# Two-layer graph attention on one core: how the first graph's input, weights and projections are brought to TensorE

## The chip, the cores and the metric

The kernel runs on 1 core of a Trainium2 chip. The metric is device time in microseconds, lower is better; three runs of the kernel before have a median of 659.2 us (658.98 to 660.24). Engines are named as in the profile: PE (TensorE), with its weight loads PEld, DVE (VectorE), ACT (ScalarE), POOL (GpSimd) and SP (SyncE, whose queue starts the loads and stores here).

## The reference, cut to what matters

Sixteen independent graphs of 512 nodes with 256 features go through two attention layers, each with a residual sum and a layer norm. The head of the program, which is what the change touches, computes for the first graph the products of layer 0:

```python
Xw = X @ Wv + bv
sj = Xw @ aw[:d, 0];  si = Xw @ aw[d:, 0]
e = leaky_relu(sj[:, None, :] + si[:, :, None] + ab[0], negative_slope=0.2)
alpha = A * exp(e);  transition = alpha / (sum(alpha, -1) + 1e-12)
H = 0
for k in range(3):
    H = H + Xk @ Wk[k] + bk[k];  Xk = transition @ Xk     # Xk starts as X
x = layernorm(x + relu(H))                                # layer 0
x = layernorm(x + attention(x))                           # layer 1: q, k, v, exp, adj
```

## The kernel before, in words

Nodes lie on 128 partitions in T = 4 tiles, features in C = 2 chunks. Every operand of a product is split into a rounded part (`_hi`) and the rest (`_lo`), and a product is three passes of TensorE: hi by hi, hi by lo, lo by hi. Each engine runs its own hand-written list of instructions; the order of the work is the order of the code, with semaphores between the engines. `step(at)` is one step of a pipeline over graphs: in step k, layer 1 of graph k, layer 0 of graph k+1 and the first products of graph k+2 go on together. Two steps stand ahead of the loop: step -2, which has only the first products of graph 0, and step -1. The change lies in step -2 and in what stands ahead of it.

On SP's queue the first loads are `xt` (the first graph's transposed input, 512 KB), the weights of order 1 and 2 into `w_raw` (semaphore `w12_loaded`), `wv0`, `aw`, `bv0` and `ab` (semaphore `wa_loaded`, which needs all four), the weights of order 0 and the biases `bk0` (semaphore `w0_loaded`), the second graph's `xt`, and then what later steps need.

On DVE: `xt_hi` and `xt_lo` for the whole input, `w_hi` and `w_lo` for each chunk of the 512 columns of order 1 and 2, then six dot products (L747, wait on `wa_loaded`) that make the two score columns, `w_hi` and `w_lo` of the remaining 258 columns (order 0 and the scores, called w0s), five small instructions for `u0_bias` (L754 to L759) and two copies of ones (L764, L765, semaphore `ones_made`). Only behind these stand the results: `y2_lo_tile`, `u0_tile` (four, one for each node tile), `sj_slopes`.

On PE: `first_step` (L550) makes the 512 columns of node tiles 0 and 1 (12 matmuls, L432), the 258 columns w0s of all four tiles (24 matmuls, L434), the 512 columns of tile 2, `si_rows` (four transposes that spread the scores, L445), and the 512 columns of tile 3. `ahead_step` follows, which is step -1: products of graph 1, `layer1_weights` (L354), and the aggregation `ty2` (L386), which waits for `alpha_lo` tile by tile.

On ACT: the evacuations `xw_tile` (L643, L644: `xw1` and `y2_hi`) of tiles 0 and 1, which wait on `ones_made`, then the two exponentials of each tile, `exps` (L681, L686), with `xw_tile` of tiles 2 and 3 between the first and the second. DVE takes their maximum (`a_max`, L860), multiplies by the adjacency (`a_mul`, L867), and POOL splits the product (`alpha_split`: L1035, L1108). `e2` has two buffers, so the third exponential pair waits for the first `a_max`. The fourth tile is split by ACT (L710) and DVE (L730). POOL's list in these steps is `xt_split` of graph 1 (L1035, L1085: it starts when that input has landed), then `alpha_split` of graph 0. Accumulators lie in eight PSUM banks under hand-written names (`XW12`, `XW0S`, `SI` and others).

Of the kernel before, what the change touches and what calls it, by code (L numbers as in the profile page):

```python
# [3 lines left out]

def gnn_two_layer_kernel(nc, x, x_t, adj_t, w0_all, wv0, bv0, aw, ab, bk0, wq_bq, wk, wv_t,
# [12 lines left out]
    EPS = 1e-5  # L38
    FIRST_LOOPED, LAST_LOOPED = 2, B - 3
# [4 lines left out]
    with ctx:  # L44
# [123 lines left out]

# [6 lines left out]
        w12_hi_made, w0s_hi_made = sem("w12_hi_made"), sem("w0s_hi_made")  # L175
        w12_split, w0s_split = sem("w12_split"), sem("w0s_split")
# [37 lines left out]


# [70 lines left out]
        def _(sp):  # L286
            def load(dst, src, semaphore):
                sp.dma_start(dst, src).then_inc(semaphore, 16)
# [18 lines left out]
            load(w_raw[:, :, 2 * D:3 * D], w0_all[0].rearrange("(p c) n -> p c n", c=C), w0_loaded)  # L307
            load(bk0_rows, bk0.to_broadcast([P, 3 * D]), w0_loaded)
# [39 lines left out]
        def _(pe):  # L348
# [257 lines left out]
        def _(act):  # L606
            def step(at):
# [91 lines left out]
                if at.is_step(-2):  # L699
                    xw_tile(2)  # L700
                    xw_tile(3)
# [21 lines left out]
            act.wait_ge(ones_made, 2)  # L723
# [4 lines left out]
        def _(dve):  # L728
# [4 lines left out]
            dve.wait_ge(xt_loaded[0], 16)  # L733
            dve.tensor_copy(xt_hi[:, :, :], xt[:, 0, :, :]).then_inc(xt_hi_ready, T)
            dve.wait_ge(xt_hi_ready, T)
            split_lo(xt_lo[:, :, :], xt[:, 0, :, :], xt_hi[:, :, :]).then_inc(xt_lo_ready, T)
            dve.wait_ge(w12_loaded, 16 * 2)
            w12, w0s = slice(0, 2 * D), slice(2 * D, 2 * D + E)
            for c in range(C):
                dve.tensor_copy(w_hi[:, c, w12], w_raw[:, c, w12]).then_inc(w12_hi_made, 1)  # L740
                dve.wait_ge(w12_hi_made, c + 1)
                split_lo(w_lo[:, c, w12], w_raw[:, c, w12], w_hi[:, c, w12]).then_inc(w12_split, 1)
# [19 lines left out]

            dve.wait_ge(consts_made, 4)
            dve.tensor_copy(y2_hi[:, :, D:E], one_zero[:, :, :]).then_inc(ones_made, 1)  # L764
            dve.tensor_copy(v_hi[:, :, D:E], one_zero[:, :, :]).then_inc(ones_made, 1)  # L765
# [23 lines left out]
            def step(at):  # L789
# [193 lines left out]
                if at.is_step(-2):  # L983
                    y2_lo_tile(at, 2)
                    y2_lo_tile(at, 3)
# [189 lines left out]
```

## Time and profile before

| | us |
|---|---|
| median of 3 runs (lowest, highest) | 659.2 (658.98, 660.24) |
| span of the profiled execution | 659.9 |
| PE busy in it | 633.5 (96%) |
| DVE busy | 594.0 (90%) |
| POOL busy | 378.8 (57%) |
| ACT busy | 312.0 (47%) |
| start of the first `exps`, step -2 | 22.13 |
| start of the last source tile of the first `ty2`, step -1 | 34.76 |

The profiled execution's own time is its span; it lies 0.7 us above the median and inside the range of the three runs. Shares of busy time are averages over the whole span. The first 35 us are another stage: there PE starts only at 7.80 us and later stands idle several times. So the head is read for itself, by the chain of waits and the order of instructions in time, and the steps behind it apart.

### The profile page before, as it was taken

To read this page: it belongs to the slowest core of one execution; us is meant where nothing else is said; L and a number is where in the kernel's file an instruction comes from. 1 tells how busy PE (TensorE), PEld (TensorE's weight loads), DVE (VectorE), ACT (ScalarE), POOL (GpSimd) and SP (SyncE) were. 2 spreads that over 40 slices of the span, in tenths; PEclk is the share of its full clock that TensorE was granted. 3 is DMA by queue.
4 is the path that set the end of the run, shared out by engine and by line. 5 is a ranking of instruction groups with operands and counts; after the bars stand their busy time and mean duration, and the time that the engine had idled before them with its cause. 6 is when DMAs were issued, how large, how long until landed. Compare 5 with 4: busy or idle time off the path is not lost.

```text
span 659.9 us, 12832 instructions
## 1 busy us (share of the span) xinstructions
PE 633.5 (96%) x4240; PEld 576.5 (87%) x4240; DVE 594.0 (90%) x1456; ACT 312.0 (47%) x643; POOL 378.8 (57%) x455
## 2 busy tenths in 40 slices
PE   4898999999999999999999999999999999999995
PEld 3787998989989898998989899898988989899884
DVE  5879999898998989899898989989899898989986
ACT  0426435463554536454453554545355453645524
POOL 2537458294674838568374765828467483843733
PEclk9988999999999999999999999999999999999998
DMA  8500210402204040030403004040220404011001
GB/s 285 185 1 33 97 33 1 160 1 69 93 1 160 0 157 2 30 129 0 159 0 119 39 0 159 0 159 0 76 82 0 159 0 159 0 40 56 9 26 64
DMA packets 12311, 45.25 MB, mean 69 GB/s; under 512 B 1536, under 2 KB 3584, under 8 KB 10240
## 3 DMA queue, kind: packets, MB, share of 16 engines
q1 hardware_dynamic: 12288, 44.97, 18.9%
q8 instruction: 12, 0.20, 0.1%
q14 instruction: 11, 0.09, 0.0%
HBM read 36.57 MB, written 8.39 MB: 68 GB/s over the span
## 4 chain that ended last, share of the span: by engine, by line
PE 60%; DVE 19%; issue 10%; POOL 6%; ACT 2%; DMA 1%; SPq 0%; POOLq 0%; DVEq 0%; ACTq 0%
PE bank L386 33%; PE bank L432 12%; PE bank L434 6%; DVE alpha L860 4%; DVE alpha L867 4%; POOL alpha_lo L1108 3%; POOL alpha_hi L1035 3%; PE bank L370 2%; PE bank L375 2%; PE bank L354 2%; PE bank L371 2%; DVE shared L919 1%; DVE g_lo L998 1%; DVE x1t_lo L730 1%; DMA shared<-in_ab_dram 1%
## 5 line engine op out<-in xcount | busy, mean ns | idle before, releaser
L386 PE MATMUL bank<-y_hi,alpha_hi 128*128 128x256 f32 (+1 forms) x512 | 147.5, 288 | 4.0 <-POOL alpha_lo L1108 2.2
L386 PE MATMUL bank<-y_hi,alpha_lo 128*128 128x256 f32 (+1 forms) x512 | 145.4, 284 | 0.0
L386 PE MATMUL bank<-y_lo,alpha_hi 128*128 128x256 f32 x512 | 145.1, 283 | 0.0
L1052 POOL TENSOR_SCALAR var<-mv 128x2 f32<-128x2 f32 x64 | 18.8, 293 | 166.4 <-DVE mv L897 150.2
L386 PEld LDWEIGHTS bank<-y_hi,alpha_hi 128*128 128x128 f32 x512 | 98.1, 192 | 9.5 <-POOL alpha_lo L1108 6.1
L1108 POOL TENSOR_TENSOR alpha_lo<-alpha,alpha_hi 128x512 fp32r<-128x512 f32 x63 | 101.7, 1614 | 5.3
L386 PEld LDWEIGHTS bank<-y_hi,alpha_lo 128*128 128x128 f32 x512 | 97.9, 191 | 0.6
L386 PEld LDWEIGHTS bank<-y_lo,alpha_hi 128*128 128x128 f32 x512 | 98.2, 192 | 0.0
L1035 POOL TENSOR_SCALAR alpha_hi<-alpha 128x512 fp32r<-128x512 f32 x63 | 53.9, 856 | 50.6 <-DVE alpha L867 50.6
L643 ACT ACTIVATE xw<-bank 128x256 f32<-128x256 f32 x64 | 24.4, 381 | 115.1 <-PE bank L432 108.9
L386 PE MATMUL bank<-v_hi,p_hi 128*128 128x258 f32 x256 | 74.8, 292 | 0.4 <-DVE p_lo L730 0.4
L386 PE MATMUL bank<-v_hi,p_lo 128*128 128x258 f32 x256 | 72.3, 282 | 0.0
L386 PE MATMUL bank<-v_lo,p_hi 128*128 128x256 f32 x256 | 71.9, 281 | 0.0
L867 DVE TENSOR_TENSOR alpha<-alpha,adj_sb 128x512 f32<-128x512 f32 x64 | 65.3, 1020 | 0.2
L730 DVE TENSOR_TENSOR p_lo<-shared,p_hi 128x512 fp32r<-128x512 f32 x64 | 61.7, 963 | 0.1
L1055 POOL TENSOR_TENSOR rstd<-var,minus_half 128x2 f32<-128x2 f32 x64 | 55.9, 873 | 9.7 <-POOL var L1052 5.2
L614 ACT ACTIVATE shared<-bank,gamma 128x512 f32<-128x512 f32 x64 | 43.7, 683 | 33.2 <-DVE gamma L1006 29.9
L621 ACT ACTIVATE p_hi<-shared 128x512 fp32r<-128x512 f32 x64 | 40.3, 630 | 39.6 <-DVE shared L795 39.6
L860 DVE TENSOR_TENSOR alpha<-alpha,e 128x512 f32<-128x512 f32 x64 | 55.1, 861 | 3.1 <-ACT e L686 2.2
L432 PE MATMUL bank<-w_hi,xt_hi 128*128 128x512 f32 x120 | 48.5, 404 | 7.8 <-DVE w_lo L730 7.8
L681 ACT ACTIVATE alpha<-bank,u 128x512 f32<-128x512 f32 x64 | 44.7, 698 | 21.0 <-PE bank L445 21.0
L637 ACT ACTIVATE y_hi<-y 128x256 fp32r<-128x256 f32 x64 | 26.8, 418 | 57.8 <-DVE y L816 57.8
(120 smaller groups left out, 1872.6 us busy)
## 6 DMA issues: line engine op xcount, KB each, us to landing
adj_sb<-in_adj_t_dram SPq DMA_DIRECT2D x16, 1024.0 KB, 6.1
xt<-in_x_t_dram SPq DMA_DIRECT2D x16, 512.0 KB, 6.8
x_sb<-in_x_dram SPq DMA_DIRECT2D x16, 512.0 KB, 5.0
out_dram<-shared SPq DMA_DIRECT2D x15, 512.0 KB, 3.0
shared<-in_w_all_dram SPq DMA_DIRECT2D x3, 256.0 KB, 4.6
out_dram<-shared SPq DMA_DIRECT2D x2, 256.0 KB, 2.0
x_bv<-in_bk_dram SPq DMA_DIRECT2D x1, 384.0 KB, 7.2
shared<-in_wq_bq_dram SPq DMA_DIRECT2D x1, 257.0 KB, 7.1
```

Source lines behind the costliest of these rows:

```text
L386: last = pe.matmul(dst[:, 0:y.shape[-1]], a[:, j, nodes(t)], y[:, j, :], start=(j == 0 and n == 0), stop=(j == T - 1 and n == 2))
L432: last12 = pe.matmul(to12[:, :], x_part, w_part[:, c, 0:2 * D], start=start, stop=stop)
L434: last0s = pe.matmul(to0s[:, 0:E], x_part, w_part[:, c, 2 * D:2 * D + E], start=start, stop=stop)
L614: act.activation(p_full[:, t, :], SCORES[t][:, :], ACT.Exp, bias=gamma[:, t:t + 1]).then_inc(p_exp_ready, 1)
L621: act.activation(p_hi[:, t, :], p_full[:, t, :], ACT.Copy).then_inc(p_hi_ready, 1)
L681: act.activation(alpha[:, t, :], SI[:, :], ACT.Exp, bias=u0[:, s2, t, D:D + 1])
L730: return dve.tensor_tensor(dst, src, plain(hi), ALU.subtract)
L860: dve.tensor_tensor(alpha[:, t, :], alpha[:, t, :], e2[:, t % 2, :], ALU.max).then_inc(max_ready, 1)
L867: dve.tensor_tensor(alpha[:, t, :], alpha[:, t, :], adj[:, s2, t, :], ALU.mult).then_inc(alpha_ready, 1)
L1035: return pool.tensor_scalar(dst, src, 1.0, 0.0, ALU.mult, ALU.add)
L1055: pool.tensor_tensor(rstd[:, a:b], var[:, a:b], minus_half[:, a:b], ALU.pow).then_inc(rstd_ready, T // 2)
L1108: pool.tensor_tensor(alpha_lo[:, at.slot(1), t, :], alpha[:, t, :], plain(alpha_hi[:, at.slot(1), t, :]), ALU.subtract).then_inc(alpha_lo_ ...
```

## The change

- The first graph's `xt` is loaded in two halves, one for each feature chunk, with a semaphore `xt0_loaded` for the first; DVE splits it half by half.
- ACT's own queue starts four loads instead of SP's: the weights of order 1, 2 and 0, and `bk0`. SP's queue keeps the others, in the same order.
- ACT runs a 128x4 copy early (with the load of its function table ahead of it), then rounds the 512 columns of order 1 and 2 (`w_hi`), which DVE did; DVE keeps `w_lo`.
- The two copies of ones stand first on DVE. ACT's wait on `ones_made` moves to the head of step -2.
- PE runs six matmuls of the identity by itself, then all 24 matmuls of the 512 columns, ordered by chunk and operand pair (hi by hi, lo by hi, hi by lo) with the four node tiles inside, then w0s, then `si_rows`.
- ACT evacuates all four tiles ahead of the first `exps`; DVE makes `y2_lo` of tiles 2 and 3 directly behind `sj_slopes`.

The diff, cut to its core:

```diff
-            load_xt(0, 0)
-
-            load(w_raw[:, :, 0:D], w0_all[1].rearrange("(p c) n -> p c n", c=C), w12_loaded)
-            load(w_raw[:, :, D:2 * D], w0_all[2].rearrange("(p c) n -> p c n", c=C), w12_loaded)
+            first = x_t[0].rearrange("(p c) n -> p c n", c=C)
+            load(xt[:, 0, 0, :], first[:, 0, :], xt0_loaded)
+            load(xt[:, 0, 1, :], first[:, 1, :], xt_loaded[0])
...
-            load(w_raw[:, :, 2 * D:3 * D], w0_all[0].rearrange("(p c) n -> p c n", c=C), w0_loaded)
-            load(bk0_rows, bk0.to_broadcast([P, 3 * D]), w0_loaded)
...
-                xw(at, (0, 1), ("w12",))
+                pe.wait_ge(consts_made, 4)
+                for _ in range(WARM_UPS):
+                    pe.matmul(XW0S[3][:, 0:P], ident[:, :], ident[:, :], start=True, stop=True)
+                for c in range(C):
+                    for n, (x_part, w_part) in enumerate(((xt_hi, w_hi), (xt_lo, w_hi), (xt_hi, w_lo))):
...
+                        for t in range(T):
+                            last = pe.matmul(XW12[t][:, :], x_part[:, c, nodes(t)], w_part[:, c, 0:2 * D],
+                                             start=(c == 0 and n == 0), stop=(c == C - 1 and n == 2))
...
                 xw(at, range(T), ("w0s",))
-                xw(at, (2,), ("w12",))
-                pe.wait_ge(consts_made, 4)
                 si_rows(at)
-                xw(at, (3,), ("w12",))
...
+                if at.is_step(-2):
+                    act.wait_ge(ones_made, 2)
                 if at.live(2):
                     xw_tile(0)
                     xw_tile(1)
-                    if not at.is_step(-2):
-                        xw_tile(2)
-                    if at.is_step(-1):
+                    xw_tile(2)
+                    if not at.live(0):
                         xw_tile(3)
...
-                if at.is_step(-2):
-                    xw_tile(2)
-                    xw_tile(3)
                 exps(1)
...
-            act.wait_ge(ones_made, 2)
...
+            act.wait_ge(consts_made, 4)
+            act.activation(var1[:, :], minus_half[:, :], ACT.Copy).then_inc(table_loaded, 1)
+            act.wait_ge(w12_loaded, 16 * 2)
+            for c in range(C):
+                act.activation(w_hi[:, c, 0:2 * D], w_raw[:, c, 0:2 * D], ACT.Copy).then_inc(w12_hi_made, 1)
...
                     sj_slopes(at)
+                    y2_lo_tile(at, 2)
+                    y2_lo_tile(at, 3)
```

Left out are ACT's four loads, which have the arguments of the four removed lines and are started by `act.dma_start`, the waits inside PE's new loop (`w12_hi_made`, `xt_hi_ready`, `xt_lo_ready`, `w12_split`, each by chunk), and DVE's list, whose new order stands in the rows below.

DVE ahead of the dot products, before (step -2 begins further down; `p_hi` is the scratch of the dot products, `shared` holds the raw weights):

```order
L734 CAST xt_hi<-xt 128x1024 [waits xt_loaded_0]
L730 TENSOR_TENSOR xt_lo<-xt,xt_hi 128x1024 [waits xt_hi_ready]
L740 CAST w_hi<-shared 128x512 [waits w12_loaded]
L730 TENSOR_TENSOR w_lo<-shared,w_hi 128x512 [waits w12_hi_made]
L740 CAST w_hi<-shared 128x512
...
L747 SCALAR_TENSOR_TENSOR p_hi,shared<-shared 128x256 [waits wa_loaded]
...
L759 TENSOR_TENSOR u_bias<-u_bias,x_bv 128x256
L764 CAST y_hi<-one_zero 128x4x2 [waits consts_made,setup_step]
L765 CAST v_hi<-one_zero 128x4x2
```

The same stretch now:

```order
L733 CAST y_hi<-one_zero 128x4x2 [waits consts_made]
L734 CAST v_hi<-one_zero 128x4x2
L739 CAST xt_hi<-xt 128x512 [waits xt0_loaded]
L729 TENSOR_TENSOR xt_lo<-xt,xt_hi 128x512 [waits xt_hi_ready]
L729 TENSOR_TENSOR w_lo<-shared,w_hi 128x512 [waits w12_hi_made]
L739 CAST xt_hi<-xt 128x512 [waits xt_loaded_0]
...
L748 SCALAR_TENSOR_TENSOR p_hi,shared<-shared 128x256 [waits wa_loaded]
```

The copies of ones went from behind `u0_bias` to the front, the rounding of `w_hi` left the list, and the input is split half by half.

ACT from its start through step -2, before (`xw` is `xw1`, `alpha` and `e` are the two exponentials):

```order
L643 ACT_TABLE_LOAD [waits w12_done]
L643 ACTIVATE xw<-bank 128x256 [waits ones_made]
L644 ACTIVATE y_hi<-bank 128x256
...
L681 ACTIVATE alpha<-bank,u 128x512 [waits sj_slope_ready,si_done]
L686 ACTIVATE e<-bank,sj_slope 128x512
L643 ACTIVATE xw<-bank 128x256 [waits w12_done]
...
L681 ACTIVATE alpha<-bank,u 128x512
```

The same stretch now:

```order
L712 DMA shared<-in_w_all_dram 128x2x256 x3
L712 DMA x_bv<-in_bk_dram 128x768
L719 ACT_TABLE_LOAD
L719 ACTIVATE var<-minus_half 128x4 [waits consts_made]
L722 ACTIVATE w_hi<-shared 128x512 [waits w12_loaded]
...
L633 ACTIVATE xw<-bank 128x256 [waits w12_done,ones_made]
...
L672 ACTIVATE alpha<-bank,u 128x512 [waits sj_slope_ready,si_done]
L677 ACTIVATE e<-bank,sj_slope 128x512
L672 ACTIVATE alpha<-bank,u 128x512
```

Four loads and the rounding stand ahead of step -2, and no evacuation stands between the first and the second pair of exponentials any more.

## Rows read from the trace of the kernel before

**Rows 1.** The page: the span, and each engine's busy time, share and instructions.

```profile
span 659.9 us, 12832 instructions
PE 633.5 (96%) x4240; PEld 576.5 (87%) x4240; DVE 594.0 (90%) x1456; ACT 312.0 (47%) x643; POOL 378.8 (57%) x455
```

**Rows 2.** Chain of waits, first 60 us: start, length (us), what.

```profile
4.10 6.53 DMA shared<-in_ab_dram
10.65 2.18 DVE p_hi L747 x12
...
15.49 1.55 DVE u_bias L759
17.07 1.15 DVE y_hi L764
...
20.00 1.34 DVE u L769 x4
...
22.13 0.69 ACT alpha L681
...
23.40 0.27 ACT xw L643
...
34.76 12.53 PE bank L386 x87
```

**Rows 3.** Windows: busy us of PE, PEld, DVE, ACT, POOL; granted clock, DMA share, GB/s.

```profile
6.00:7.00 1.00, 0.00 (x0) 0.00 (x0) 0.68 (x3) 0.00 (x0) 0.00 (x0) 1.00 0.99 283
...
8.00:9.00 1.00, 1.00 (x3) 0.81 (x4) 0.69 (x1) 0.00 (x0) 0.00 (x0) 1.00 0.40 117
```

**Rows 4.** Timeline, 0 to 22 us: start, us, instruction, count [idle before <-releaser].

```profile
1.19 1.28 SPq L288 DMA_DIRECT2D shared<-in_w_all_dram  x2
...
6.50 0.43 DVE L740 CAST w_hi<-shared 128x512 fp32r<-128x512 f32 x1 [0.28 <-DMA shared<-in_w_all_dram]
...
8.79 0.63 PE L432 MATMUL bank<-w_hi,xt_lo 128*128 128x512 f32 x1
...
9.22 0.63 PE L432 MATMUL bank<-w_hi,xt_hi 128*128 128x512 f32 x1
...
10.79 1.28 ACT L643 ACT_TABLE_LOAD   x1 [10.79 <-PE bank L432]
...
11.21 0.39 PE L432 MATMUL bank<-w_hi,xt_lo 128*128 128x512 f32 x1
...
11.44 0.39 PE L432 MATMUL bank<-w_hi,xt_hi 128*128 128x512 f32 x1
...
12.92 0.43 DVE L751 CAST w_hi<-shared 128x516 fp32r<-128x516 f32 x1
...
13.92 1.46 POOL L1035 TENSOR_SCALAR x1t_hi<-xt 128x512 fp32r<-128x512 f32 x2 [12.29 <-DMA xt<-in_x_t_dram]
14.06 0.83 DVE L754 TENSOR_TENSOR u_bias<-x_bv 128x256 f32<-128x256 f32 x1
...
15.46 2.73 POOL L1085 TENSOR_TENSOR x1t_lo<-xt,x1t_hi 128x512 fp32r<-128x512 f32 x2
...
18.40 0.29 PE L434 MATMUL bank<-w_hi,xt_hi 128*128 128x258 f32 x1
...
18.52 0.28 PE L434 MATMUL bank<-w_lo,xt_hi 128*128 128x258 f32 x1
```

**Rows 5.** Timeline, 24 to 35 us: the first graph's alpha tiles.

```profile
25.69 0.69 DVE L860 TENSOR_TENSOR alpha<-alpha,e 128x512 f32<-128x512 f32 x1 [0.17 <-ACT e L686]
26.42 1.67 DVE L867 TENSOR_TENSOR alpha<-alpha,adj_sb 128x512 f32<-128x512 f32 x1
...
32.43 0.63 ACT L710 ACTIVATE alpha_hi<-alpha 128x512 fp32r<-128x512 f32 x1 [4.46 <-DVE alpha L867]
```

**Rows 6.** Windows, columns as in the other windows: one slow stretch, and all later steps.

```profile
36.00:37.00 1.00, 1.00 (x7) 1.00 (x7) 0.54 (x2) 0.39 (x1) 0.92 (x2) 0.50 0.00 0
50.00:660.00 610.00, 597.27 (x4037) 544.27 (x4036) 558.03 (x1371) 299.04 (x612) 360.96 (x427) 0.99 0.17 61
```

More of the change, by code:

```diff
@@ L38, in gnn_two_layer_kernel @@
     EPS = 1e-5
+    WARM_UPS = 6
     FIRST_LOOPED, LAST_LOOPED = 2, B - 3
@@ L175, in gnn_two_layer_kernel @@
         w12_hi_made, w0s_hi_made = sem("w12_hi_made"), sem("w0s_hi_made")
+        xt0_loaded, table_loaded = sem("xt0_loaded"), sem("table_loaded")
         w12_split, w0s_split = sem("w12_split"), sem("w0s_split")
@@ L550, in first_step @@
             def first_step(at):
-                xw(at, (0, 1), ("w12",))
+                pe.wait_ge(consts_made, 4)
[3 more added lines that the diff above has]
+                    for n, (x_part, w_part) in enumerate(((xt_hi, w_hi), (xt_lo, w_hi), (xt_hi, w_lo))):
+                        if n == 0:
+                            pe.wait_ge(w12_hi_made, c + 1)
+                            wait(pe, xt_hi_ready, at.chunk(2, c))
+                        elif n == 1:
+                            wait(pe, xt_lo_ready, at.chunk(2, c))
+                        else:
+                            pe.wait_ge(w12_split, c + 1)
+                        for t in range(T):
+                            last = pe.matmul(XW12[t][:, :], x_part[:, c, nodes(t)], w_part[:, c, 0:2 * D],
+                                             start=(c == 0 and n == 0), stop=(c == C - 1 and n == 2))
+                            if c == C - 1 and n == 2:
+                                last.then_inc(w12_done, 1)
                 xw(at, range(T), ("w0s",))
-                xw(at, (2,), ("w12",))
-                pe.wait_ge(consts_made, 4)
                 si_rows(at)
-                xw(at, (3,), ("w12",))
             def layer1_weights(at):
@@ L721, in step, with load @@
                         act.activation(v_hi[:, t, 0:D], V[t][:, 0:D], ACT.Copy).then_inc(v_hi_ready, 1)
-            act.wait_ge(ones_made, 2)
+            def load(dst, src, semaphore):
+                act.dma_start(dst, src).then_inc(semaphore, 16)
+            load(w_raw[:, :, 0:D], w0_all[1].rearrange("(p c) n -> p c n", c=C), w12_loaded)
+            load(w_raw[:, :, D:2 * D], w0_all[2].rearrange("(p c) n -> p c n", c=C), w12_loaded)
+            load(w_raw[:, :, 2 * D:3 * D], w0_all[0].rearrange("(p c) n -> p c n", c=C), w0_loaded)
+            load(bk0_rows, bk0.to_broadcast([P, 3 * D]), w0_loaded)
+            act.wait_ge(consts_made, 4)
[3 more added lines that the diff above has]
+                act.activation(w_hi[:, c, 0:2 * D], w_raw[:, c, 0:2 * D], ACT.Copy).then_inc(w12_hi_made, 1)
             steps(act, step, -2)
@@ L730, in split_lo @@
                 return dve.tensor_tensor(dst, src, plain(hi), ALU.subtract)
[L733 to L737, printed above, removed]
+            dve.wait_ge(consts_made, 4)
+            dve.tensor_copy(y2_hi[:, :, D:E], one_zero[:, :, :]).then_inc(ones_made, 1)
+            dve.tensor_copy(v_hi[:, :, D:E], one_zero[:, :, :]).then_inc(ones_made, 1)
             w12, w0s = slice(0, 2 * D), slice(2 * D, 2 * D + E)
             for c in range(C):
-                dve.tensor_copy(w_hi[:, c, w12], w_raw[:, c, w12]).then_inc(w12_hi_made, 1)
+                dve.wait_ge(xt_loaded[0] if c else xt0_loaded, 16)
+                dve.tensor_copy(xt_hi[:, c, :], xt[:, 0, c, :]).then_inc(xt_hi_ready, T // C)
+                dve.wait_ge(xt_hi_ready, (c + 1) * (T // C))
+                split_lo(xt_lo[:, c, :], xt[:, 0, c, :], xt_hi[:, c, :]).then_inc(xt_lo_ready, T // C)
                 dve.wait_ge(w12_hi_made, c + 1)
@@ L761, in _ @@
             dve.wait_ge(setup_step, layer0_steps)
-            dve.wait_ge(consts_made, 4)
-            dve.tensor_copy(y2_hi[:, :, D:E], one_zero[:, :, :]).then_inc(ones_made, 1)
-            dve.tensor_copy(v_hi[:, :, D:E], one_zero[:, :, :]).then_inc(ones_made, 1)
             def u0_tile(at, t):
```

3 lines of the change are left out of this document (removed).

## The prediction

> **What bounds the kernel now.** The page first: PE is busy 96% of 659.9 us, DVE 90% [rows 1]. The change touches none of that body of steps, only what stands ahead of it, so the question is when the body starts, and whether an earlier start is kept. The chain of waits, in order of time, gives the head in its links [rows 2]: the load of `ab`, issued at 4.10, is waited for until 10.63; DVE's dot products run from 10.65; through `u0_bias` and the copy of ones DVE goes on to 18.22; the four `u0` tiles end at 21.34; the first `exps` start at 22.13; and the last source tile of the first `ty2` starts at 34.76, from where the chain is PE alone for 12.5 us. From 50 us to the end PE is busy 597.3 of 610 us [rows 6], and no load or clock outside the loop sets a date there, so I pass a head that is shorter by so much on to the end in full.
>
> So the three stretches that count are: start to dot products (10.65 us), dot products to first `exps` (11.5 us), `exps` to last `ty2` tile (12.6 us).
>
> **First stretch: when the dot products can start.** They need two things now.
>
> One is the four loads of `wa_loaded`. On SP's queue two weight loads leave from ahead of them (1.28 us of issue [rows 4]) and one more half of the input stands there (0.4 to 0.6 us, no more than one of these), so `ab` is issued some 0.8 us earlier; at an unchanged 6.53 us [rows 2] it lands at about 9.8. The DMA engines show room for it: their share, 0.99 at 6 us, is 0.40 from 8 to 9 us [rows 3], while these loads were on their way. Against it: the weights of order 0 and `bk0`, which were queued behind, now come on a second queue beside them. The late bound is the time by which all of these had landed before: the cast that needs `bk0` followed the dot products without a gap at 12.92 [rows 4], so 12.9 at the latest. Should the second graph's input also push in ahead, it is 13.9, when POOL got it [rows 4].
>
> The Trainium skill (DMA: Bandwidth & Descriptors, section Issuing engines are not separate DMA queues) says that loads of several issuing engines run on the same 16 DMA engines and interleave, so that a second issuer saves only issue time. By that rule the early bound of 9.5 below falls away, with 9.8 as the best that the loads allow and 0.03 less for the larger gain; the dip in the DMA share speaks for idle time that a second queue can fill, which the rule does not count.
>
> The other is DVE's own list, and it is new. The weights of order 1 and 2 were waited for until 6.50 [rows 4]; I keep 6.4 for them (bounds 6.0, if half a microsecond of earlier issue carries through, and 7.0, if SP's loads share the engines with them). ACT's rounding of one chunk costs 0.63 us by the same shape at 32.43 [rows 5], against DVE's 0.43 [rows 4], so `w_hi` of chunk 0 is there at about 7.1. Behind `w_lo` of chunk 0, which waits for it, stand the second half of the input (cast, subtraction) and `w_lo` of chunk 1 on DVE. At 0.7 us for a subtraction of 512 columns (from the cast at 12.92 to the addition at 14.06 are 1.14, less 0.43 for the cast [rows 4]) and 0.4 for a cast that is 7.1 + 0.7 + 0.4 + 0.7 + 0.7 = 9.6. Before, DVE idled here; now it is done just as the loads arrive. I take **10.0 for the start of the dot products, a gain of 0.6 us** (bounds 9.5, with the weights at 6.0 and idle DMA time for the loads, and 12.9, the late bound above: +1.1 and -2.3).
>
> ACT's part ahead of that is covered: four issues at about 0.6 us from 0.7 us on, a table load of 1.28 us (which stood at 10.79 and was free there) [rows 4], and a tiny copy end near 4.6, before the weights land at 6.4. Without that cover each microsecond would be one on the first matmul only. The six identity matmuls start after the identity is made, at some 1.7 us. A 128-column product is not in the trace in this form; between six at 0.12 (the pitch of 258 columns at 18.40 [rows 4]) and six at 0.85 us, twice the pitch of 512 columns at 8.79 [rows 4], they take 0.7 to 5.1 us and are over before 7.1 either way: nothing. ACT's wait on `ones_made` moves ahead of its whole step, but the copies of ones now stand first on DVE: nothing.
>
> **Second stretch: dot products to first `exps`.** The sum on DVE: dot products 2.2 us [rows 2], cast and subtraction of w0s 1.25 (12.83 to 14.06 [rows 2, 4]). Then `u0_bias` and the copies of ones took 14.06 to 18.22, 4.2 us; two additions of 256 columns at the price of a dot product (0.36) and the small ones at 0.1 each would be some 1.3 us, so 2.9 us of it are stalls, and they lie exactly beside POOL's split of the second graph's input, 13.92 to 18.19 [rows 4]. The copies of ones alone took 1.15 us of it [rows 2]; they leave this place, and so does a round trip through ACT, which waited for them (18.22 to 20.00, to the `u0` tiles [rows 2]), of which the two `y2_lo` subtractions, about 0.75 us, remain.
>
> The stalls do not leave. The second graph's input is issued two microseconds earlier, so POOL's 4.2 us fall at about 11.7 to 15.9, still beside DVE's chain, now beside the dot products and w0s. I keep 2.9 us (bounds 1.9, the part that `u0_bias` alone had, and 4.2, all of POOL's time). New sum: 2.2 + 1.25 + 1.1 for `u0_bias` + 2.9 + 0.75 + 1.34 for `u0` [rows 2] + 0.8 for `si_rows` = 10.3 against 11.5. **Gain 1.2 us** (bounds +2.2 and -0.1).
>
> The Trainium skill (SBUF — State Buffer, section Who interferes with whom) says that a DVE instruction with two SBUF inputs and a GpSimd one that reads SBUF exclude each other for the whole instruction. By the rule in full the stall is POOL's whole 4.2 us and this stretch gives nothing; the row shows 2.9 of 4.2, because the weight subtraction at the start had been let through.
>
> PE must not be later than DVE there. Its first wide matmul comes at about 7.2 instead of 7.8. Wide matmuls start 0.43 us apart at 8.79 and 0.23 apart at 11.21, that is 1.2 and 2.4 GHz for 512 columns and what lies between them [rows 4]; the granted clock at 8 us reads 1.00 [rows 3], but the pitch decides. All 24 now stand ahead of w0s, where 12 did: eight at 0.43 and sixteen at 0.23 end near 14.3. The 24 of w0s at 0.12 [rows 4] take 2.9 us: 17.7 if w0s is split by 14.8. DVE wants the first at 10.0 + 4.55 + 2.9 + 0.75 = 18.2. So PE has half a microsecond to spare: hidden, but not by much.
>
> **Third stretch: `exps` to the last tile of `ty2`.** Between the first and second pair of exponentials ACT evacuated two tiles, four instructions of 0.27 us [rows 2], 1.1 us. The second `a_max` waited for that pair and started at 25.69 [rows 5]; of the 1.1 us I count 0.9 at most, since the first `a_mul` has to end as well. But POOL splits the tiles in turn, and DVE and POOL hold each other up there: the second `a_mul` took 1.67 us beside the 0.69 of the `a_max` ahead of it, both of 512 columns [rows 5]. An earlier `a_max` partly runs into POOL's rounding. I take **0.5 us** (bounds 0.9 and 0.1). PE loses its 12 late wide matmuls from here, but it waited at the end of this stretch for `alpha_lo`, so they were free.
>
> **Sum.** 0.6 + 1.2 + 0.5 = 2.3 us. Against the profiled execution 659.9 - 2.3 = 657.6 us; its span lies 0.7 above the median, so 659.2 - 2.3 = **656.9 us**.
>
> **The rivals.**
>
> *Larger gain.* The loads come at the early bound, POOL's split falls so that DVE is stalled 1.9 us, and the exponentials' full 0.9 comes through: 1.1 + 2.2 + 0.9 = 4.2, so 655.0. For it speaks the idle DMA time; against it that DVE's new list ends at 9.6 whatever the loads do. A middle of this case is 655.6.
>
> *Nothing to be measured.* The change doesn't do what it says: the second queue brings the dot products no earlier (0), POOL's whole split stalls DVE (-0.1), and the alpha tiles hang on POOL (0.1): 659.2. Between this and the forecast lies 658.4.
>
> *Slower, by the queues.* The place is the wait for `ab`. From 12.3 on its lateness has eaten the other 1.7 us, and beyond that each microsecond costs one. If the second graph's 512 KB and ACT's loads all share the engines ahead of it, it is 13.9: -3.25 + 1.7 = -1.55, so 660.8.
>
> *Slower, by PE.* If the clock stays at the lower level through the projections, 24 at 0.43 end at 17.5 and 24 w0s at 0.24 at 23.3; with the last `u0` and `si_rows`, 1.15 us, the `exps` start at 24.4, 2.3 later, less 0.5: 661.0. It decides from a w0s end of 21.5 on, where the other terms are eaten. Against it: before, the level rose during the first wide matmuls, and the identity matmuls only add activity.
>
> *The clock at the first `ty2`.* After its waits PE ran at half its clock there (granted 0.50 at 36 us [rows 6]), for some 3.5 us, which costs about 1.7. The waits of that place stay, so I keep it, but with other dates this can come out 1.6 better or worse; that goes into the range.
>
> **How the numbers follow.** A measurement of this kernel tells apart about 0.2%, 1.3 us, so faster is below 657.9 and slower above 660.5. Forecast 0.53 and larger gain 0.17: 0.70 faster. Nothing 0.21. Queues 0.05 and PE 0.04: 0.09 slower. The range leaves out the two slower cases and the far end of the larger gain: 654.8 to 659.4.
>
> **What would show it.** Right: the dot products start near 10, with DVE idle for less than 0.5 us before them; POOL's split of the second input starts before 13 and DVE's instructions beside it are two to four times as long as elsewhere; the first `exps` start near 20.3; the last tile of the first `ty2` near 32.4; the steps behind it keep their length. Wrong: the dot products wait for `ab` beyond 11; or PE's w0s end after the `u0_bias` instructions, so that DVE waits for PE; or the start at `ty2` is early by over 2 us and the end is not.

## The result, and the profile after

| | kernel before | changed kernel |
|---|---|---|
| median beside each other (runs) | 659.72 (6) | 664.15 (6) |
| ratio of the two, 95% interval | | 1.0056 (1.0033 to 1.0079) |
| range of those runs | 658.98 to 662.75 | 662.38 to 665.88 |
| profiled execution: its time, its span | span 659.9 | 662.38, span 660.1 |

The change makes the kernel slower by 0.56%, some 3.7 us (the two medians of six lie 4.4 us apart); 656.9 us had been forecast, with 659.4 as the upper end. The time outside the span is the same with and without the second queue (about 2.2 us: 662.38 less 660.1 here, and the median of 660.36 less a median span of 658.20 in 35 runs of the kernel before), so the loss lies in the span. It also follows that the profiled execution's time is not its span, though the section on the time before equates them: the span of 659.9 stands for a time near 662, some 2.9 us above the median of 659.2 and not 0.7. The forecast took its gain off the median and is not touched by that.

The page of the changed kernel: span, engines, and ACT's DMA queue (packets, MB, share of 16 engines), which is new.

```profile
span 660.1 us, 12862 instructions
PE 636.1 (96%) x4252; PEld 578.3 (88%) x4252; DVE 593.6 (90%) x1456; ACT 313.1 (47%) x646; POOL 377.8 (57%) x455
...
q10 hardware_dynamic: 960, 1.18, 0.7%
```

Its chain of waits in the first 50 us (start, length, what), to lay beside [rows 2]:

```profile
3.49 8.41 DMA shared<-in_ab_dram
...
11.92 2.58 DVE p_hi L748 x12
14.59 0.66 DVE w_hi L752
...
21.84 0.69 ACT alpha L672
...
33.91 13.71 PE bank L363 x87
```

`ab` is issued 0.6 us earlier and waited for 8.41 us instead of 6.53, so the dot products start at 11.92 and not at 10.65. Behind them the chain is shorter, and the first `exps` come 0.3 us earlier than before. This was the shortest span of the six (660.1; their median is 661.75), and the execution of the kernel before that stands ahead of the prediction was one of the long ones. By these two alone the kernels look alike. A second execution of each, on one chip, shows what is usual. The changed kernel's chain there (span 662.6):

```profile
3.50 9.41 DMA shared<-in_ab_dram
...
12.94 3.00 DVE p_hi L748 x12
...
16.04 1.31 DVE w_hi L752
...
17.44 1.58 DVE w_lo L729
...
19.15 4.63 PE bank L411 x24
...
24.97 0.69 ACT alpha L672
...
37.04 12.57 PE bank L363 x87
```

the chain of the kernel before (span 657.7), and two rows of its timeline, the first dot product and the first of the `exps`:

```profile
5.17 7.78 DMA x_bv<-in_bk_dram
...
12.97 0.44 DVE w_hi L751
...
14.34 4.64 PE bank L434 x24
```

```profile
9.03 0.43 DVE L747 SCALAR_TENSOR_TENSOR p_hi<-shared 128x256 fp32r<-128x256 f32 x1 [0.76 <-DMA shared<-in_ab_dram]
...
20.85 0.69 ACT L681 ACTIVATE alpha<-bank,u 128x512 f32<-128x512 f32 x1 [3.57 <-PE bank L445]
```

The dot products start at 12.94 against 9.03, and the `exps` at 24.97 against 20.85. In the kernel before the wait for `bk0`, which was hidden in [rows 4], has taken over from that for `ab`: the cast of w0s stands at 12.97, as it did at 12.92. In the changed kernel the same cast stands at 14.59 and 16.04, with no wait of its own, because the dot products end so late. The landing of the same loads scatters by 1 to 1.6 us between executions of one program, and one profile of each had hidden the difference.

### The profile page after: what moved, and what is told of

Its sections match the earlier page's. It is cut to its first block, busy times and chain, and to the rows that moved or that the text cites. A ratio compares the mean times of both kernels' runs of the same rounds, so it can differ in the third digit from the quotient of the medians.

```text
span 660.1 us, 12862 instructions
## 1 busy us (share of the span) xinstructions
PE 636.1 (96%) x4252; PEld 578.3 (88%) x4252; DVE 593.6 (90%) x1456; ACT 313.1 (47%) x646; POOL 377.8 (57%) x455
## 3 DMA queue, kind: packets, MB, share of 16 engines
q10 hardware_dynamic: 960, 1.18, 0.7%
## 4 chain that ended last, share of the span: by engine, by line
PE 70%; DVE 17%; issue 7%; POOL 3%; DMA 1%; ACT 1%; SPq 0%; POOLq 0%; DVEq 0%; ACTq 0%
PE bank L363 34%; PE bank L409 11%; PE bank L411 6%; PE bank L331 4%; PE bank L347 3%; DVE alpha L859 3%; PE bank L348 3%; PE bank L352 3%; DVE alpha L866 3%; DMA shared<-in_ab_dram 1%; DVE p_lo L729 1%; DVE shared L918 1%; DVE shared L792 1%; PE bank L481 1%; DVE x1t_lo L729 1%
## 5 line engine op out<-in xcount | busy, mean ns | idle before, releaser
L1133 POOL TENSOR_TENSOR x_bv<-x,bv_row 128x256 f32<-128x256 f32 x64 | 53.0, 857 | 0.0
```

Source lines behind the costliest of these rows:

```text
L1133: pool.tensor_tensor(x1_bv[:, t, :], x1[:, t, :], bv1_row[:, :], ALU.add).then_inc(x1_bv_ready, 1)
```

## The experiments

All times are medians of 12 runs (6 for e15), each beside 29 to 35 runs of the kernel before on the same chip, whose median was 659.4 to 661.2 (the first comparison has 6 beside 6); so kernels are compared by ratio, of this kernel to the kernel before. The table gives dates of one profiled execution each: the first dot product, the first `exps`, the score columns (`sj_slope`) of the second step, and the end.

| kernel | ratio (95% interval) | dot products | `exps` | second step | span |
|---|---|---|---|---|---|
| before, first profile | | 10.65 | 22.13 | 52.49 | 659.9 |
| before, again | 0.9990 (0.9975 to 1.0005) | 9.03 | 20.85 | 50.70 | 657.7 |
| changed | 1.0056 (1.0033 to 1.0079) | 11.92 | 21.84 | 52.82 | 660.1 |
| changed, again | 1.0050 (1.0031 to 1.0068) | 12.94 | 24.97 | 54.81 | 662.6 |
| e1 changed, all loads on SP | 0.9967 (0.9950 to 0.9985) | 10.42 | 20.16 | 50.55 | 657.4 |
| e2 before, four loads on ACT | 1.0049 (1.0024 to 1.0073) | 12.00 | 23.36 | 54.35 | 661.6 |
| e3 changed, no identity | 1.0045 (1.0028 to 1.0062) | 12.96 | 24.79 | 54.08 | 659.0 |
| e4 before, `bk0` on ACT | 1.0023 (1.0003 to 1.0043) | 10.35 | 21.71 | 51.98 | 656.9 |
| e5 changed, repeated rows | 1.0000 (0.9988 to 1.0012) | 10.34 | 20.29 | 50.46 | 658.5 |
| e6 changed, two loads on ACT | 0.9984 (0.9972 to 0.9996) | 9.73 | 18.99 | 48.97 | 657.7 |
| e7 as e1, 16 identity | 0.9967 (0.9952 to 0.9982) | 10.96 | 19.14 | 49.23 | 656.8 |
| e8 changed, `ab` apart | 1.0010 (0.9998 to 1.0022) | 11.47 | 21.59 | 51.53 | 659.5 |
| e11 as e7, repeated rows | 0.9946 (0.9927 to 0.9966) | 10.00 | 19.26 | 48.92 | 656.3 |
| e12 before, repeated rows | 0.9983 (0.9963 to 1.0003) | 8.20 | 17.70 | 47.90 | 656.9 |
| e13 changed, `bk0` repeated | 1.0027 (1.0010 to 1.0045) | 11.48 | 23.33 | 53.47 | 660.4 |
| e14 changed, `bk0` on SP | 0.9992 (0.9976 to 1.0009) | 10.24 | 19.92 | 50.35 | 658.9 |
| e15 changed, identity ahead of w0s | 1.0068 (1.0042 to 1.0095) | 13.35 | 25.31 | 54.66 | 662.0 |
| e16 as e11, POOL's split later | 0.9965 (0.9950 to 0.9980) | 9.52 | 18.23 | 47.67 | 654.5 |

In every row the span lies 604.9 to 609.0 us behind the second step's date, 607.3 in the mean with a standard deviation of 1.0. A straight line through the 17 rows that have a ratio rises by 0.14%, or 0.9 us, for each microsecond of that date (correlation 0.91). So a head that is earlier or later is passed on to the end nearly in full, and what is left over between two single executions, up to some 4 us, belongs to the steps behind. One profile is also one execution of twelve: those of e1 and e14 are the longest of their twelve, those of e3 and e4 the shortest.

### Which part of the change costs the time

Three theories: A, the second queue has a fixed cost outside the span; B, it makes the loads land late in the head; C, TensorE's clock at the first `ty2` is the loss.

e1 puts the four loads back on SP's queue, in the order of before, and keeps everything else of the change:

```diff
-            act.dma_start(...)      # orders 1, 2 and 0, bk0
+            load(...)               # the same four, on SP's queue, in the places of before
```

> The changed kernel with all loads on SP's queue again, in the order of before (input halves, weights of order 1 and 2, wv0, aw, bv0, ab, weights of order 0, bk0); all else as changed. The changed kernel took 664.15 us (span of its profiled execution 660.1). Theory A, a second load queue costs time outside the span (about 4 us): 658.5 to 660, with a span near that. Theory B, the second queue only delays ab inside the head (dot products at 11.9 instead of 10.65): the dot products start near 11.0, the time falls by 1 us to about 663. Theory C, the clock at the first ty2 (half speed for 6.5 us instead of 3.5) is what costs: time as changed within 1.5 us, half-speed stretch above 6 us again.

Measured: 657.97 us, ratio 0.9967; the median span falls by 2.35 us (658.20 to 655.85). Chain and timeline of e1:

```profile
7.81 8.25 PE bank L546 x24
16.06 2.90 PE bank L415 x24
18.99 0.44 DVE u L763
...
20.16 0.69 ACT alpha L676
```

```profile
10.42 0.43 DVE L745 SCALAR_TENSOR_TENSOR p_hi<-shared 128x256 fp32r<-128x256 f32 x1 [0.20 <-DMA shared<-in_ab_dram]
...
15.01 0.41 DVE L757 TENSOR_TENSOR u_bias<-u_bias,x_bv 128x256 f32<-128x256 f32 x1
```

DVE waits only 0.20 us for `ab`, and the chain is now PE's, 24 wide matmuls and then 24 of w0s without a gap. DVE is done with `u0_bias` at 15.4 and then waits for PE. So the rest of the change gains in sum what had been forecast, though by another path, and the second queue alone turns 2.4 us of gain into a loss. B is right on the place and not on the size: it had 663 us for this kernel. The first `ty2` takes 13.12 us here, 0.6 more than in [rows 2], so C's mechanism is at work in a kernel that gains, and is not what makes the loss.

e2 is the reverse, the kernel before with nothing but the four loads moved:

```diff
-            load(...)               # orders 1, 2 and 0, bk0, on SP's queue
+            act.dma_start(...)      # the same four
```

> The kernel before with one part of the change: the four loads (weights of order 1, 2, 0 and bk0) on ACT's queue. Theory A: 663 to 664, with a span that grows by 1.3 at most. Theory B: dot products near 11.9, span and time up by about 1.3 us, 660.5 to 661. Theory C: as before within 1.3 us.

Measured: 663.75 us, ratio 1.0049, 3.35 us more span. Its chain:

```profile
2.83 9.15 DMA shared<-in_ab_dram
...
12.00 2.17 DVE p_hi L750 x12
```

```profile
9.51 0.43 DVE L743 CAST w_hi<-shared 128x512 fp32r<-128x512 f32 x1 [3.37 <-DMA shared<-in_w_all_dram]
```

Issued at 2.83, earlier than in the kernel before (4.10) and in the changed one (3.49), `ab` lands at 11.98. The weights of order 1 and 2, first on the new queue, are late as well: DVE gets them at 9.51 (6.50 in [rows 4]), so that its own list alone would have held the dot products until 11.73. These are not reads of one row, so it is not only such loads that come late. A falls with both kernels: outside the span the time is 2.0 to 2.2 us in all of them by the medians. B stands as to the place; of the size it had expected 1.3 us here, and 3.35 were measured.

e3 takes the identity matmuls away (`WARM_UPS = 0`):

> The changed kernel without the six identity matmuls. Theories A and B: 664 as changed. Theory C in the form that the identity matmuls shift the clock's later fall: the half-speed stretch at the first ty2 becomes short (3.5 us) and the time falls by 1.2 us. The first wide matmuls run at half speed in any case.

Measured: 663.28 us, 1.0045, as the changed kernel within the intervals. The identity matmuls neither cause the loss nor save any of it that these runs can tell.

e4 moves `bk0` alone in the kernel before:

```diff
-            load(bk0_rows, bk0.to_broadcast([P, 3 * D]), w0_loaded)
+            act.dma_start(bk0_rows, bk0.to_broadcast([P, 3 * D])).then_inc(w0_loaded, 16)
```

> The kernel before with a single load, bk0, on ACT's queue; no engine waits for that load on the path (the cast that needs it follows the dot products). Theory A in the form of a fixed cost of a second queue: 662 to 664 although the span stays at 660. Theory B: ab is hardly delayed, 659.5 within 1 us. Theory C: 659.5 within 1 us.

Measured: 661.53 us, 1.0023, between the 659.5 of B and C and the 662 of A; one load of 384 KB on the second queue costs some 1.5 us by the ratio (0.2 to 2.8 by its interval). The profiled execution is the shortest of the twelve and does not show where. What comes late in it is the first input: DVE starts at 5.97 instead of 4.20.

### Why the loads land late

`aw`, `bv0`, `ab` and `bk0` are each one row in DRAM that all 128 partitions read. B1: many reads of one row hold each other up. B2: two queues share the same DMA engines, whatever they read. In e5 the host lays these four arrays out as 128 equal rows; queues, bytes and order stay:

```diff
-            load(aw_row, aw.to_broadcast([P, 2 * D]), wa_loaded)    # bv0, ab, bk0 alike
+            load(aw_row, aw, wa_loaded)
```

> The changed kernel with both queues as they are, but `aw`, `bv0`, `ab` and `bk0` lie in DRAM as 128 equal rows, so that each partition reads a row of its own; the bytes moved are the same. Theory B1 (the loads behind `wa_loaded` are late because many reads of one and the same DRAM row, now with those of `bk0` beside them, hold each other up): `ab` lands by 10.3 us, the dot products start by 10.5, and the time is 657 to 660 us. Theory B2 (two queues share the same 16 DMA engines, so SP's loads are late whatever they read): `ab` lands at 11.5 or later, and the time is 663 to 665 us, that of the changed kernel.

Measured: 660.57 us, ratio 1.0000, half a microsecond above what B1 had set and far from B2's 663 to 665. DVE does not wait at all ahead of the dot products at 10.34. The form of these loads thus takes away the loss, but not all that the second queue costs: e1 has one-row reads and one queue, nearly the same dates in its profile, and a ratio of 0.9967, with intervals that do not meet. Where those 0.3% go is not shown. Windows from 8 to 10 us (busy us of PE, PEld, DVE, ACT, POOL; granted clock, DMA share, GB/s), of the changed kernel, of the same in its second execution, and of e5:

```profile
8.00:9.00 1.00, 1.00 (x3) 0.81 (x4) 0.90 (x3) 0.18 (x1) 0.00 (x0) 1.00 1.11 84
9.00:10.00 1.00, 1.00 (x3) 0.74 (x3) 1.00 (x2) 0.00 (x0) 0.00 (x0) 1.00 0.72 126
```

```profile
8.00:9.00 1.00, 1.00 (x3) 0.81 (x3) 0.90 (x3) 0.12 (x1) 0.00 (x0) 1.00 0.45 99
9.00:10.00 1.00, 1.00 (x4) 0.71 (x4) 1.00 (x2) 0.00 (x0) 0.00 (x0) 1.00 0.53 134
```

```profile
8.00:9.00 1.00, 1.00 (x3) 0.81 (x4) 0.93 (x2) 0.39 (x1) 0.00 (x0) 1.00 0.86 317
9.00:10.00 1.00, 1.00 (x4) 0.81 (x3) 0.96 (x2) 0.00 (x0) 0.00 (x0) 1.00 0.86 321
```

With one row for all, the engines move 84 to 134 GB/s while the share reads anything from 0.45 to 1.11; with a row for each partition the same loads move at 320. On ACT's queue the same 960 packets of 1.18 MB take 0.7% of the engines' time in the page above (0.6% in the second execution), and in e5's:

```profile
q10 hardware_dynamic: 960, 1.18, 0.5%
```

e12 asks the same of the kernel before, whose DMA share of 0.40 at 8 to 9 us [rows 3] the prediction had read as idle time:

> The kernel before with the same four loads as 128 equal rows and no other edit. Theory B1: the dip of the DMA share at 8 to 9 us (0.40) is gone, since it was not idle time but slow reads of one row; `ab` lands at 9.3 to 9.9 (10.63 before), the dot products start by 10.0, and the time falls by 0.5 to 1.2 us. Theory B2: the dip stays, `ab` lands at 10.4 or later, and the time is within 0.4 us of the kernel before.

Measured: 659.54 us, 0.9983 (the interval just reaches 1). The window:

```profile
8.00:9.00 1.00, 1.00 (x4) 0.81 (x3) 1.00 (x6) 0.00 (x0) 0.00 (x0) 1.00 1.05 375
```

The dip is gone and the dot products start at 8.20 without a wait. What looked like room were loads in flight, moving slowly. That these reads are slow is shown on one queue too; the gain here cannot be told from zero with confidence. (In this one profile the second step comes 2.8 us ahead of the quicker profile of the kernel before; by the ratio the gain is 1.1 us.) Why reads of one row are slow, none of these runs shows.

e6 leaves only the weights of order 1 and 2 on ACT's queue; order 0 and `bk0` go back behind `ab`:

> The changed kernel with only the two weight loads of order 1 and 2 on ACT's queue; the weights of order 0 and `bk0` are back on SP's queue behind `ab`. Theory B2 (sharing by two queues): what ACT's queue has beside SP's is 512 KB and not 1152, and it is over by 8 us, so `ab` lands at 10.0 to 10.8 and the time is 658.5 to 661 us. Theory B1 (reads of one row): `bk0` no longer runs beside `aw`, `bv0` and `ab`, so `ab` lands by 10.3 and the time is 657 to 659.5 us. If neither holds, `ab` stays at 11.5 or later and the time at 663 or more.

Measured: 659.75 us, 0.9984, the dot products at 9.73 without a wait, which both theories allow. Two further kernels divide the rest. e14 takes `bk0` alone back to SP's queue; e13 leaves it on ACT's, but as 128 rows, while `aw`, `bv0` and `ab` stay one row each. (The expectations of these two call it B3 that `bk0` is what collides; e8's, below, uses that name for another idea.)

> The changed kernel with `bk0` alone back on SP's queue, behind `ab`; the three weight loads stay on ACT's. B3 (it is `bk0`): `ab` lands by 10.3 and the time is 0 to 0.25% below the kernel before, near that of the kernel with both loads back. Rival (the weights of order 0 beside them matter as much): `ab` at 11 or later and the time 0.2% or more above the kernel before.

> The changed kernel with only `bk0`, on ACT's queue, as 128 equal rows; `aw`, `bv0` and `ab` are one row for all partitions as they were. Theory B3 (the one-row reads of `bk0` collide with the one-row reads on SP's queue): `ab` lands by 10.8 us and the time is at most 0.15% above the kernel before. Rival B4 (each one-row load is slow by itself as soon as other traffic runs beside it): `ab` lands at 11.3 or later and the time stays 0.3 to 0.5% above.

Measured: e14 658.38 us, 0.9992, dot products at 10.24, as expected of `bk0`. e13 660.80 us, 1.0027: the dot products at 11.48 come when B4 had them, the time lies between the two expectations. So of the 0.50 to 0.56% of loss some 0.3% go with the one-row form of `bk0` beside the other one-row loads, and about as much again with its bytes on a second queue ahead of them; taking it off that queue takes all of the loss away. The split into two halves is an estimate, since the intervals of e13 and of the changed kernel overlap. Neither B1 nor B2 is the whole.

e8 gives `ab` a semaphore of its own and loads it behind the second graph's input; the dot products wait for three loads:

```diff
-            dve.wait_ge(wa_loaded, 16 * 4)
+            dve.wait_ge(wa_loaded, 16 * 3)
...
+            dve.wait_ge(ab_loaded, 16)       # ahead of the score bias
```

> The changed kernel with `ab` on a semaphore of its own, loaded behind the second graph's input; the dot products wait only for `wv0`, `aw` and `bv0`, and the score bias waits for `ab` later. Theory B3 (the load of 128 single values is what is late): the dot products start by 10.3 us and the time is 659 to 661 us. Theories B1 and B2 (the whole group of loads is held up): `bv0` lands within 0.7 us of where `ab` landed (11.9), the dot products start at 11.2 or later, and the time is 662.5 to 664.5 us.

Measured: 661.82 us, 1.0010, with dot products at 11.47 that wait for `bv0`. The date is as B1 and B2 have it, the time between the expectations. It is not the single values of `ab` that are slow; but by this one profile a small advance of the dot products (from 11.92 and 12.94) gives back more than itself, which leads on.

### Why some 2 us of lateness cost more than that

The same kernel again, and its neighbour as a measure of repetition:

> The changed kernel unaltered, another execution on the chip of the runs beside it. Its profile of the first time, the fastest of its six runs, shows only 0.3 us of loss by the second step, but the median lost 3.5 us of span. Theory B (the loads are late in the head, by an amount that varies): `ab` lands at 12 to 13.5 us here, and the second step's score columns (52.8 us then, 52.5 in the kernel before) come at 53 us or later. Rival D (the loss lies in the steps behind the head): the head is as in the first profile, and the steps behind it are longer by 2 us or more than in the kernel before. Time: 663 to 665 us on a chip where before has 660 to 661.

> The kernel before unaltered, as a measure of what a repetition differs by: ratio 0.999 to 1.001. `ab` lands at 10.3 to 11 us, and the second step's score columns come at 52 to 53 us.

Measured: 664.57 us, 1.0050, and 660.70 us, 0.9990. In the changed kernel's second execution the steps behind the head are not longer (662.6 less 54.81 is 607.8; 607.4 in the first profile of before), so the loss is in the head, as theory B has it. `ab` of the kernel before landed at 9.0 and its second step came at 50.70, both earlier than I had expected (10.3 to 11, and 52 to 53): my scatter was too small. The stretch from the dot products to the `exps` is 9.92 us in one execution of the changed kernel and 12.03 in the other. What POOL's split costs DVE is the same in both: from the first dot product to the end of `u0_bias` DVE takes 7.06 and 7.01 us, and 4.44 in e16 below, where nothing runs beside it. But in the longer one the split lies beside the last dot products and DVE's whole cast and subtraction of w0s (3.00, 1.31 and 1.58 us in the chain above; 2.17, 0.44 and 0.91 in e2, where it begins behind the dot products), so that PE waits, then runs w0s at the lower clock:

```profile
19.15 0.36 PE L411 MATMUL bank<-w_hi,xt_hi 128*128 128x258 f32 x1 [3.08 <-DVE w_lo L729]
```

```profile
19.00:20.00 1.00, 0.85 (x7) 0.88 (x8) 0.93 (x7) 0.00 (x0) 0.00 (x0) 1.00 0.64 255
20.00:21.00 1.00, 1.00 (x7) 1.00 (x7) 1.00 (x3) 0.00 (x0) 0.00 (x0) 0.54 0.85 351
21.00:23.00 2.00, 2.00 (x11) 2.00 (x11) 0.87 (x3) 0.00 (x0) 0.00 (x0) 0.50 0.97 401
```

After 3.08 us without work the granted clock falls from 1.00 to 0.50, the lower of the two levels (1.2 GHz), from the second microsecond of w0s on, and 24 matmuls take 4.63 us instead of the 2.90 of e1. e13 and e3 show the same, 4.39 and 4.42. In the first profile PE's idle time there was 1.25 us and the clock stayed. The kernel before pays it as well, 4.64 us in the chain above; there the evacuations and `y2_lo` stand beside it on DVE and ACT.

e15 puts six identity matmuls into this gap:

```diff
+                for _ in range(WARM_UPS):
+                    pe.matmul(XW0S[3][:, 0:P], ident[:, :], ident[:, :], start=True, stop=True)
                 xw(at, range(T), ("w0s",))
```

> The changed kernel with six more identity matmuls between the wide matmuls and w0s. In its second profile PE stood idle for 3.1 us there and the 24 of w0s took 4.63 us, at twice the pitch from the eighth on, against 2.9 at the upper clock. Theory (part of the loss is PE's clock after that idle time): w0s take 2.9 to 3.3 us, and the time is 0.1 to 0.3% below the changed kernel's, 0.25 to 0.45% above the kernel before. Rival: VectorE's list sets the first `exps` anyway, w0s are not shorter, and the time stays 0.45 to 0.6% above.

Measured: 663.92 us, 1.0068 in six runs. `ab` landed later still, at 13.32; the six ended after 1.50 us, PE stood idle for 2.47 us again, and w0s took

```profile
19.59 4.53 PE bank L411 x24
```

So the edit did not do what it was meant for, and what a higher clock would give back there is not measured; the 4.63 us less the 2.90 of e1, 1.7 us, is an estimate of the most.

### What can be had

e7 adds to e1 sixteen identity matmuls, up to the first wide matmul (`WARM_UPS = 16`):

> The first experiment's kernel (all loads on SP's queue) with 16 identity matmuls in place of 6, which end near 7.7 us, so that PE does not stand idle ahead of its first wide matmul. There PE is what the first graph waits for: 24 wide matmuls from 7.8 to 16.1 us. If the lower clock after the idle time makes them that long, they end by 14.5 now, the first `exps` start 1 us earlier than 20.2, and the time is 656 to 657.5 us. If DVE's list or POOL's split of the second input sets the date, the first `exps` stay within 0.3 us of 20.2 and the time is 657.5 to 658.5 us.

Measured: 658.81 us, 0.9967. The first four wide matmuls of e1 and of e7:

```profile
7.81 2.07 PE L546 MATMUL bank<-w_hi,xt_hi 128*128 128x512 f32 x4 [3.21 <-ACT w_hi L719]
```

```profile
7.17 1.20 PE L546 MATMUL bank<-w_hi,xt_hi 128*128 128x512 f32 x4 [0.29 <-ACT w_hi L719]
```

With 16 identity matmuls PE stands idle for 0.29 us ahead of them instead of 3.21, they take 1.20 us instead of 2.07, and all 24 end at 13.0 instead of 16.1. The `exps` come at 19.14, a microsecond earlier, as the clock explanation has it; the rest is lost to DVE's wait for `bk0`, until 13.44, which is on the chain now. And yet the ratio is that of e1: one microsecond is at the limit of what these intervals can tell. e11 is e7 with the repeated rows, e16 adds to that a wait that holds POOL's split until `u0_bias` is made (`pool.wait_ge(setup_step, 11)`):

> The changed kernel with all loads on SP's queue, 16 identity matmuls and `aw`, `bv0`, `ab` and `bk0` as 128 equal rows in DRAM. Theory B1 (reads of one row are slow on one queue too): `ab`, which landed at 10.95 us with one row for all partitions, lands by 9.8, `bk0` (13.4) by 12, DVE's list has no wait from 9.6 on, the first `exps` start at 17.8 to 18.6 (19.1 without the repeated rows), and the time is 656.5 to 658 us, 0.4 to 0.6% below the kernel before. Theory B2 (only two queues collide): `ab` stays at 10.7 to 11.2 and the time at 658 to 659.

> The kernel of e11 (all loads on SP's queue, 16 identity matmuls, repeated rows) with GpSimd's split of the second graph's input held until `u0_bias` is made. If VectorE's stalls beside that split cost 1 to 2 us of the chain (the two instructions of `u0_bias` at its end took 1.56 us there), the first `exps` start at 17.3 to 18.3 instead of 19.3 and the time is 0.6 to 0.8% below the kernel before (0.54 without the edit). Rival: the split, later now, holds up the `u0` tiles or graph 1's first products instead, and the time is 0.4 to 0.55% below.

Measured: e11 657.12 us, 0.9946, the best ratio of all, though its interval overlaps those of e1, e7 and e16. Its `exps`, at 19.26, were not earlier than e7's; in that execution POOL's split fell beside `u0_bias`. e16 657.30 us, 0.9965, less of a gain than either side had set: in its profile DVE's list runs from 9.52 to 13.96 without a stall, but the split then holds up `sj_slope` (1.28 us in the chain) and graph 1's first products. Holding the split moves the stall and shows no gain.

## Why the prediction was wrong, by its own steps

*The first stretch* is the step that failed. The landing of `ab` was put at 9.8 and the start at 10.0, a gain of 0.6. The start was at 11.92 and 12.94 (12.96 and 13.35 in e3 and e15, whose loads are the same); against the mean of the two executions of before, 9.84, that is 2.6 us of loss. Two readings led there. The DMA share of 0.40 [rows 3] was taken as room for a second queue, though 117 GB/s stood beside it while the loads that were waited for had long been issued; e12 shows that the dip is made by the one-row reads themselves. And "an unchanged 6.53 us" from issue to landing was carried over, where the trace had only one queue; it became 8.4 to 9.8. The second graph's input shows the same: issued some 2 us earlier, it let POOL start at 13.47 and 14.28, against 13.92 and 14.50 before and the 11.7 that had been put. Before, only the wait for `bk0`, to about 12.9, lies behind `ab`; by the cast of w0s, which needs both, the change loses 1.7 and 3.1 us. The late bound of 12.9 was near the truth, and should have weighed as much as the early one.

The Trainium skill (DMA: Bandwidth & Descriptors, section Issuing engines are not separate DMA queues) speaks of interleaving, with issue time as the only thing saved. The trace agrees as far as that goes, 0.6 us of issue; that loads issued earlier land 2 to 3 us later is more than the sentence lets expect, and here the runs decide.

*DVE's own list.* Right in kind: it ended at 10.1, with the weights at 7.0 (the bound; 6.4 had been taken), and in e1, e5, e6 and e16 the dot products follow it within 0.2 us or at once.

*The second stretch.* Forecast 10.3, measured 9.92 and 12.03. The 2.9 us kept for stalls beside POOL held: 2.6 in both executions (7.06 and 7.01 less the 4.44 of e16). PE's half a microsecond of slack did not. The first wide matmul came at 7.72 and 7.66 instead of 7.2, eleven to thirteen ran at the lower clock instead of eight, and the 24 ended at 15.8 and 16.1 instead of 14.3. With late dot products PE then stood idle before w0s and, in the second execution, lost its clock. With early ones, in e1, the stalls are nearly gone (5.00 us from the first dot product to the end of `u0_bias`, 0.36 of it a wait for `bk0`), and it is PE's w0s, to 18.96, that DVE waits for, as in the second execution: one of the signs of being wrong that the prediction had named. The forecast had the pieces, the bounds of the stalls and the rival by PE, but treated them as independent of the first stretch. Its 0.12 us for each matmul of w0s came from the row at 18.40 [rows 4], the end of a group that had run mostly at the lower clock; it holds in e1 (2.90 us for 24) and not after a long wait (4.63). For want of that link *Slower, by the queues*, the rival that came true, was priced too low: 1 us for each from 12.3 on, 660.8 at the worst.

*The third stretch.* Right: from the first `exps` to the last tile of `ty2` 12.07 us in both executions, against 12.63 and 12.61: 0.56 for the forecast 0.5.

*Passed on in full.* Right as a rule, by the table. But the changed kernel loses another 0.5 to 1.2 us inside the first `ty2`, 13.71 and 12.57 us against 12.53 and 12.04, at granted 0.50 for longer. The changed kernel, the kernel before at the same place, and the chain of its second execution:

```profile
34.00:40.00 6.00, 6.00 (x28) 6.00 (x29) 1.95 (x7) 0.83 (x2) 3.69 (x5) 0.50 0.00 1
```

```profile
39.00:40.00 1.00, 1.00 (x11) 1.00 (x10) 0.64 (x3) 0.42 (x1) 0.00 (x0) 1.00 0.00 0
```

```profile
33.46 12.04 PE bank L386 x87
```

That is the clock rival, within the ±1.6 given for it.

*The sum.* With the queue left alone (e1) it comes out, 2.35 us for 2.3, but partly by luck. Against the means of the two executions of before (9.84 and 11.65), e1's first stretch loses 0.6 instead of gaining as much, its second gains 1.9 instead of 1.2 by the path through PE, its third the 0.5. With the queue, the means of two executions give -2.6 + 0.7 (11.65 to 10.98) - 0.3 (`exps` to the second step, 30.1 to 30.4), -2.2 in all, where the median span lost 3.35 beside 35 runs. The missing microsecond is not settled. Two profiles of each kernel do not fix a mean to better than that, and the granted clock over the whole span is a little lower with the change (mean of 12 runs 0.988, of 35 of before 0.990), for which I have no cause. Among those 35 runs a clock lower by that much goes with some 0.6 us more span, so it may be a part of it.

## What to carry to other kernels

A dip in the DMA share is room only if nothing waited for is in flight: read GB/s and the issue dates beside it before counting on it. Loads in which all partitions read one row were slow and easily held up here; with a second queue beside them, laying them out as rows took the loss away (e5), while on one queue alone its gain was not clear of zero (e12). At least keep other traffic, above all more of their kind, from starting beside them. Take the date of a landing from more than one execution before building a sum of tenths on it.

## What the runs showed of the hardware that I had not expected

- While loads of one DRAM row into 128 partitions are in flight, the DMA engines move little: in the window from 8 to 9 us 84 and 99 GB/s in the changed kernel and 117 before (195 in its second execution, with 116 from 10 to 11 us), where 317 (e5) and 375 (e12) are moved with the same bytes as 128 rows.
- A second queue with earlier issue can make a load land later: `ab` issued at 2.83 in e2 landed at 11.98, issued at 4.10 in the kernel before at 9.0 and 10.63.
- The step length behind the head, from one `sj_slope` to the next, takes values from 38.3 to 39.6 us (36.4 to 36.5 for the first), differently in each execution of one program. Over the 18 profiles the sum of fourteen scatters by a standard deviation of a microsecond.
